# Experts' gate and up products as three fp32r passes over split weights in a three-layer perceiver block

### What is the reference?

```python
def cross_attention(query, context, mask, Wq, bq, Wkv, bkv, Wout, bout, num_heads):
    ...
    scores = jnp.einsum('bhid,bhjd->bhij', q, k) * scale
    scores = jnp.where(mask[:, None, None, :], -jnp.inf, scores)
    attn = jax.nn.softmax(scores, axis=-1)
    out = jnp.einsum('bhij,bhjd->bhid', attn, v)
    ...

def _L0_ffn_ref(x, gate_w, wg, wu, wd, sg, su, sd):
    DIM, INTER, E, TOP_K = 256, 128, 8, 2
    ...
    scores = jax.nn.softmax(xf @ gate_w.T, axis=-1)
    _, idx = jax.lax.top_k(scores, TOP_K)
    weights = jnp.take_along_axis(scores, idx, axis=-1) * ROUTE_SCALE
    cw = cw.at[jnp.arange(N)[:, None], idx].add(weights)
    g = jnp.einsum('nd,efd->nef', xf, wg)
    u = jnp.einsum('nd,efd->nef', xf, wu)
    h = jax.nn.silu(g) * u
    y = jnp.einsum('nef,edf->ned', h, wd)
    routed = jnp.einsum('ned,ne->nd', y, cw)
    shared = jax.nn.silu(xf @ sg.T) * (xf @ su.T) @ sd.T
    return (routed + shared).reshape(B, S, D)

x = x + _L0_xattn_ref(_layernorm(x), ctx_1024, mask, ..., 16)      # 16 heads of 16, 4096 keys
x = x + _L0_attn_ref(_layernorm(x), ...)                           # gated linear recurrence
x = x + _L0_ffn_ref(_layernorm(x), ...)                            # 8 experts, top 2, and a shared one
```

### What does the change do?

The gate and up weights (gu, 256 x 2304) are cut into gu_high (cast to fp32r) and gu_low (the rest, written over gu) by GpSimd, behind its work on the seventh pair's maxima and ahead of that on the eighth's. The normalised activations get a high part (a second copy on ScalarE) and a low part (a subtraction on VectorE). Each group of gate and up products becomes high x high, high x low and low x high, and the first of these passes of group 0 stands ahead of the logits. The semaphore of the weights' load is its own.

```diff
@@ -184,7 +184,11 @@
         kp0 = sb("kp0", [P, 2, S], F32R, scope=keys)
         keys.close()
         last = ExitStack()
-        gu = sb("gu", [P, NC, GROUPS * 512 + 256], scope=last)
+
+        raw_gu = ExitStack()
+        gu = sb("gu", [P, NC, GROUPS * 512 + 256], scope=raw_gu)
+        raw_gu.close()
+        gu_low = sb("gu_low", [P, NC, GROUPS * 512 + 256], F32R, scope=last)
         wd = sb("wd", [P, E + 1, D], scope=last)
         ao_pad = sb("ao_pad", [P, HPB, D], scope=last)
         gT = sb("gT", [P, NC, E], scope=last)
@@ -231,6 +235,7 @@
         on = sb("on", [P, NQ, D], scope=ahead_of)
         onT = sb("onT", [P, NC, T], scope=ahead_of)
         rden = sb("rden", [P, NQ, H - 2], scope=ahead_of)
+        gu_high = sb("gu_high", [P, NC, GROUPS * 512 + 256], F32R, scope=ahead_of)
         ahead_of.close()
         sb("keys1", [P, 2 * S], scope=loop)
         kp = [kp0, kp1]
@@ -263,6 +268,8 @@
         yfT = sb("yfT", [P, NC, P], scope=rec)
         xn3 = sb("xn3", [P, D], scope=rec)
         xn3T = sb("xn3T", [P, NC, P], scope=rec)
+        xn3_high = sb("xn3_high", [P, NC, P], F32R, scope=rec)
+        xn3_low = sb("xn3_low", [P, NC, P], F32R, scope=rec)
         lg = sb("lg", [P, E], scope=rec)
         pr = sb("pr", [P, E], scope=rec)
         mx1 = sb("mx1", [P, 1], scope=rec)
@@ -280,7 +287,7 @@
         block = top.enter_context(nc.Block())
         NCK = 2 * NCH
         FILL = 16 * 2 * len(K_PARTS)
-        LATE = (8 + HPB) * 16
+        LATE = (7 + HPB) * 16
 
         def key_bank(c):
 
@@ -394,7 +401,7 @@
                     for q, c0, _ in FIRST_PIECES:
                         sp.wait_ge(sem(f"piece{q}_{c0}"), FILL)
                     sp.dma_start(gT[:, :, :], gateT.rearrange("(c p) n -> p c n", p=P)).then_inc(sem("late_loaded"), 16)
-                    sp.dma_start(gu[:, :, :], guT.rearrange("(c p) n -> p c n", p=P)).then_inc(sem("late_loaded"), 16)
+                    sp.dma_start(gu[:, :, :], guT.rearrange("(c p) n -> p c n", p=P)).then_inc(sem("gu_loaded"), 16)
                     sp.dma_start(wd[:, :, :], downT.rearrange("e f d -> f e d")).then_inc(sem("late_loaded"), 16)
                     sp.wait_ge(sem("ao_padded"), 1)
                     for hh in range(HPB):
@@ -512,6 +519,17 @@
                 pool.wait_ge(sem("consts"), 2)
                 pool.memset(ao_pad[:, :, :], 0.0).then_inc(sem("ao_padded"), 1)
 
+            def split_experts():
+
+                for i in range(SLOTS):
+                    pool.wait_ge(sem(f"slot_filled{i}"), FILL * 2)
+                pool.wait_ge(sem("gu_loaded"), 16)
+                for c in range(NC):
+                    pool.tensor_copy(gu_high[:, c, :], gu[:, c, :]).then_inc(sem("gu_parts"), 1)
+                pool.wait_ge(sem("gu_parts"), NC)
+                for c in range(NC):
+                    pool.tensor_tensor(gu_low[:, c, :], gu[:, c, :], gu_high[:, c, :].bitcast(F32), ALU.subtract).then_inc(sem("gu_parts"), 1)
+
             for pair in range(PAIRS):
                 split_max(pair)
                 if pair == 1:
@@ -519,6 +537,8 @@
                     constants()
                 if pair == 3:
                     last_constants()
+                if pair == PAIRS - 2:
+                    split_experts()
 
             inverse_root("ln2", NQ)
             tok_heads = lambda t, q: t[:, q, :].rearrange("p (h e) -> p h e", h=H)
@@ -873,17 +893,28 @@
                 m = transpose(ps[:, 3, c * P:(c + 1) * P], xn3[:, c * P:(c + 1) * P], ident[:, :])
             m.then_inc(sem("x_turned"), 1)
             keep_warm(WARM["copy"], 6)
+            def gate_up_part(i, x_part, w_part):
+                width = 256 if i == GROUPS else 512
+                for c in range(NC):
+                    m = pe.matmul(ps[:, i, 0:width], x_part[:, c, :], w_part[:, c, i * 512:i * 512 + width],
+                                  start=x_part is xn3_high and w_part is gu_high and c == 0, stop=x_part is xn3_low and c == NC - 1)
+                return m
+
+            def gate_up(i):
+                gate_up_part(i, xn3_high, gu_high)
+                gate_up_part(i, xn3_high, gu_low)
+                gate_up_part(i, xn3_low, gu_high).then_inc(sem("gu_done"), 1)
+
+            pe.wait_ge(sem("gu_parts"), 2 * NC)
             pe.wait_ge(sem("xT_ready"), NQ + 1)
+            gate_up_part(0, xn3_high, gu_high)
+            pe.wait_ge(sem("xT_ready"), NQ + 2)
             for c in range(NC):
                 m = pe.matmul(ps[:, 7, 0:E], xn3T[:, c, :], gT[:, c, :], start=c == 0, stop=c == NC - 1)
             m.then_inc(sem("logits"), 1)
-
-            def gate_up(i):
-                width = 256 if i == GROUPS else 512
-                for c in range(NC):
-                    m = pe.matmul(ps[:, i, 0:width], xn3T[:, c, :], gu[:, c, i * 512:i * 512 + width],
-                                  start=c == 0, stop=c == NC - 1)
-                m.then_inc(sem("gu_done"), 1)
+            gate_up_part(0, xn3_high, gu_low)
+            pe.wait_ge(sem("x3_low"), 1)
+            gate_up_part(0, xn3_low, gu_high).then_inc(sem("gu_done"), 1)
 
             def turn_hidden(i):
 
@@ -902,7 +933,6 @@
                     m = pe.matmul(ps[:, 7, 0:D], hT[:, e, :], wd[:, e, :], start=e == 0, stop=e == E)
                 return m
 
-            gate_up(0)
             gate_up(1)
             gate_up(2)
             gate_up(3)
@@ -1055,7 +1085,8 @@
             mixed(3)
 
             act.wait_ge(sem("x_turned"), NQ + 1)
-            copy(xn3T[:, :, :], ps[:, 3, 0:T].rearrange("p (c t) -> p c t", c=NC)).then_inc(sem("xT_ready"), 1)
+            for dst in (xn3_high, xn3T):
+                copy(dst[:, :, :], ps[:, 3, 0:T].rearrange("p (c t) -> p c t", c=NC)).then_inc(sem("xT_ready"), 1)
             act.wait_ge(sem("lg_shifted"), 1)
             act.activation(pr[:, :], lg[:, :], ACT.Exp).then_inc(sem("lg_exp"), 1)
 
@@ -1319,6 +1350,9 @@
             dve.tensor_scalar(xn3[:, :], x_sb[:, OWN, :], mv[:, 0, 0:1], None, ALU.subtract).then_inc(sem("ln3_centred"), 1)
             variance("ln3", 1)
             refine("ln3", rstd[:, 0:1], veps[:, 0:1], newt[:, 0:1])
+            dve.wait_ge(sem("xT_ready"), NQ + 2)
+            dve.tensor_tensor(xn3_low[:, :, :], ps[:, 3, 0:T].rearrange("p (c t) -> p c t", c=NC), xn3_high[:, :, :].bitcast(F32),
+                              ALU.subtract).then_inc(sem("x3_low"), 1)
 
 
             dve.wait_ge(sem("logits"), 1)
```

### What does the profiler show before the change?

The page is one execution under the profiler, slowest core; times in us unless marked ns, Lnnn a source line. Parts: engine busy times, 40 slices in busy tenths (PEclk is TensorE's granted clock), DMA queues, the critical chain, the costliest instruction groups (busy, mean ns, idle before and its releaser), DMA issues.

```text
span 282.3 us, 5964 instructions; the slowest of 8 cores (281.1 to 282.3 us)
## 1 busy us (share of the span) xinstructions
PE 270.0 (96%) x2430; PEld 168.5 (60%) x2430; DVE 214.3 (76%) x308; ACT 183.6 (65%) x243; POOL 42.5 (15%) x72
## 2 busy tenths in 40 slices
PE   6889999988999999999999999999999999998996
PEld 2468888766765555555565555555564655675554
DVE  3595588887999999899988999998986250577451
ACT  2465644422269887887889887888888777463141
POOL 7443437300005000002000000000000000106000
DMA  5645334220369852369986515500000000000000
GB/s 143 223 126 159 111 130 136 70 78 30 101 118 204 210 111 70 74 137 281 235 183 131 102 23 103 111 2 0 2 2 0 3 2 0 2 0 0 2 1 19
DMA packets 9883, 24.26 MB, mean 86 GB/s; under 512 B 3016, under 2 KB 5640, under 8 KB 8424
## 3 DMA queue, kind: packets, MB, share of 16 engines
q1 hardware_dynamic: 9568, 23.62, 34.1%
q10 hardware_dynamic: 288, 0.27, 0.5%
HBM read 10.93 MB, written 0.13 MB: 39 GB/s over the span
## 4 chain that ended last, share of the span: by engine, by line
PE 81%; DVE 10%; DMA 3%; ACT 3%; issue 2%; POOL 1%; SPq 0%; ACTq 0%; DVEq 0%
PE ps L670 21%; PE ps L603 17%; PE ps L656 12%; PE ps L573 8%; DVE pm L1139 7%; PE ps L586 7%; PE ps L548 3%; PE ps L884 3%; DMA ctx_raw<-in_ctxT 3%; PE ps L595 3%; PE ps L902 1%; ACT pT L1004 1%; PE ps L683 1%; PE ps L564 1%; PE ps L842 1%
## 5 line engine op out<-in xcount | busy, mean ns | idle before, releaser
L1139 DVE TENSOR_REDUCE pm<-ps 128x2 f32<-128x1024 f32 (+1 forms) x159 | 154.4, 1011 | 13.5 <-PE ps L603 11.9
L1004 ACT ACTIVATE pT<-ps 128x1024 f32<-128x1024 f32 x128 | 124.5, 1023 | 26.9 <-PE ps L656 23.8
L603 PE MATMUL ps<-kslot,qall 51*128 51x512 f32 x256 | 69.8, 456 | 2.9 <-DVE pm L1139 2.3
L670 PE MATMUL ps<-pT,vall 128*17 128x256 f32 x1024 | 70.5, 383 | 0.1
L656 PE MATMUL ps<-qall,kslot 51*128 51x256 f32 x512 | 57.4, 297 | 0.9 <-ACT pT L1004 0.7
L656 PEld LDWEIGHTS ps<-qall,kslot 51*128 51x128 f32 x512 | 44.5, 185 | 17.0 <-ACT pT L1004 7.5
L603 PEld LDWEIGHTS ps<-kslot,qall 51*128 51x128 f32 x256 | 29.3, 184 | 28.8 <-DVE pm L1139 19.4
L670 PEld LDWEIGHTS ps<-pT,vall 128*17 128x17 f32 x1024 | 22.0, 96 | 26.5 <-issue 7.7
L476 POOL CAST mt<-nm 128x4 fp32r<-128x4 f32 x8 | 1.5, 190 | 150.2 <-DVE nm L1145 150.2
L937 ACT ACTIVATE kp<-ps,cols 128x512 fp32r<-128x512 f32 x16 | 11.0, 689 | 18.3 <-PE ps L573 18.3
L924 ACT ACTIVATE vall<-ps 128x512 f32<-128x512 f32 x16 | 9.9, 621 | 16.0 <-PE ps L586 16.0
(11 more groups left out here) (202 smaller groups left out, 256.8 us busy)
## 6 DMA issues: line engine op xcount, KB each, us to landing
kslot<-kp SPq DMA_DIRECT2D x72, 128.0 KB, 4.0
ctx_raw<-in_ctxT SPq DMA_DIRECT2D x8, 512.0 KB, 4.2
kslot<-kp SPq DMA_DIRECT2D x42, 64.0 KB, 2.4
gu<-in_guT SPq DMA_DIRECT2D x1, 2304.0 KB, 13.8
wd<-in_downT SPq DMA_DIRECT2D x1, 1152.0 KB, 14.4
kslot<-kp SPq DMA_DIRECT2D x12, 32.0 KB, 1.9
bc<-in_rows SPq DMA_DIRECT2D x1, 288.0 KB, 3.9
wlast<-in_wlast SPq DMA_DIRECT2D x1, 258.0 KB, 6.4
```

What stands on the lines that cost most here:

```text
L603: return pe.matmul(ps[:, bank, :], qall[rows, pair, qt * P:(qt + 1) * P], kslot[half_slot(pair, kc // 4)][rows, kc % 4 * CH:(kc % 4 + 1) * ...
L670: m = pe.matmul(ps[32 * i:32 * i + HD + 1, 7, 0:T], vall[:, 2 * pair + i // 2, 2 * u + i % 2, :], pT[s % PROBS][:, i, :], start=u == 0, st ...
L1004: act.activation(pT[s % PROBS][:, :, :], ps[:, score_bank(s):score_bank(s) + 2, :].rearrange("p a (j t) -> p (a j) t", j=2), ACT.Exp, scal ...
L1139: dve.tensor_reduce(pm[:, g0:g0 + blocks], ps[:, bank:bank + blocks, :], AX.X, ALU.max).then_inc(sem("unit_read"), 1)
```

### How long did it take before?

| | before |
|---|---|
| median of 3 runs | 285.56 us (285.14 to 286.85) |
| profiled execution | 284.0 us, span 282.3 us |
| PE busy | 270.0 us (96%) |
| DVE busy | 214.3 us (76%) |
| ACT busy | 183.6 us (65%) |
| POOL busy | 42.5 us (15%) |
| granted TensorE clock | 1.00 on all cores |

### What did the forecast say?

TensorE, running without a pause at the end, was taken as the bound: 1.5 us from four groups of 512 columns plus 0.15 us from the 256-column group, about 1.6 us off, gave 284.0 us, range 283.2 to 285.5 us.

### Faster or slower?

New time over old: 0.9932, so faster.

The changed kernel takes 283.22 us (median of 10 runs, 282.46 to 284.85) against 285.44 us for the kernel before, run beside it on the same chip. The ratio is 0.9932 with a 95% interval of 0.9908 to 0.9956: 0.7% faster, about 1.9 us. Some executions are slower as a whole, up to 317.6 us for the kernel before; they are left out of every ratio, interval and mean here, while the medians are over all runs. The profiled execution's time is 284.85 us. Its slowest core, core 7, had a span of 283.1 us, its core 2 one of 279.1 us.

What follows compares the result with a forecast made beforehand.

Steps and rivals of the forecast that it cites:

- The sum: End of the program, gate and up products: 1.5 + 0.15 = about 1.6 us comes off.
- the group of 256 columns: Last gate and up group: at half of both pitches, it saves another 0.15 us.
- The fp32r products: Experts' four groups of 512 columns: 24 x 0.228 = 5.5 us after the change.
- the fp32 groups: Experts' four groups of 512 columns before the change: four matmul instructions each, about 7.0 us together.
- the prediction's own rule: Experts' group of 256 columns: priced at half of both pitches of a 512-column group, saving 0.15 us.
- The first pass ahead of the logits: Experts' part: the first two new products precede the logits, so the router's chain starts about 0.46 us later.
- the router's chain: Experts' part: starts about 0.46 us later, yet ends before TensorE turns the first hidden tiles.
- GpSimd's work: Behind the seventh pair's maxima: casts and subtractions, 16.2 us in a 20.81 us gap, ending some 4 us early.
- the rival: Pairs' maxima: GpSimd slows VectorE ten per cent over 16 us or overruns 3 us; about 288.6 us, chance 0.06.

### Why was the prediction right, and which of its terms were off?

The prediction said 284.0 us with a range of 283.2 to 285.5 us, faster by 1.6 us, all of it at the end. Measured were 283.22 us against 285.44 us, about 1.9 us less (0.4% to 0.9% faster). The direction, the place and the mechanism were right. The sum gave 0.2 us too much: it priced the new products too low and left out a later start. The measured time lies only 0.02 us inside the range. A second measurement of the same kernel gave 284.07 us, so that the first one still fell inside is in part luck.

**The main cause.** The experts' gate and up products stand where TensorE works without a pause up to the end, and three fp32r passes are shorter there than one fp32 product. The logits and the four groups of 512 columns together took 7.40 us before (266.23 to 273.63 us) and take 6.10 us after (265.13 to 271.23 us). With the logits put back ahead of all passes, the 24 fp32r matmuls of the four groups stand in one piece and take 5.65 us, where the sixteen fp32 instructions took 6.95 us: 1.30 us less in either way. Another 0.17 us is gained between the two transposes around the group of 256 columns, and 0.08 us is lost because the first matmul starts 0.53 us behind the copy and not 0.45. That is 1.30 + 0.17 - 0.08 = 1.39 us, and from the copy of the activations to the last operation the trace has 13.80 us before and 12.41 us after. No other stretch from the sixth pair on differs by more than 0.02 us, and in the repeated measurement the span of the median core was 281.53 us before and 280.10 us after, 1.43 us less.

**The fp32r products were mis-sized.** The prediction priced all 24 at one pitch, 0.228 us from start to start, taken from the key projections (the two rows it named are 0.22 us apart, and over four steps, from 39.17 to 40.08 us, it is 0.2275): 5.5 us. They took 5.65 us: 0.56 us for the first two and 0.231 us each from there. The slow start could have been read from the key projections of the kernel before, where the second matmul starts 0.34 us behind the first:

```profile
38.83 0.50 PE L573 MATMUL ps<-ctx_high,wk_high 128*128 128x512 f32 x1
39.17 0.40 PE L573 MATMUL ps<-ctx_low,wk_high 128*128 128x512 f32 x1
39.40 0.39 PE L573 MATMUL ps<-ctx_high,wk_low 128*128 128x512 f32 x1
```

Nothing that was run tells why the pitch behind it is some 0.004 us longer in the experts' part. The smaller terms: the fp32 groups took 6.95 us and not about 7.0, the later start of 0.08 us was not in the sum, and the group of 256 columns gave 0.17 us where the sum had 0.15. By the prediction's own rule, half the gain of one group of 512, that term would have been 0.19 us. Together these make the tail 1.4 us shorter and not 1.6.

**The first pass ahead of the logits.** The prediction counted on no gain from it and expected the router's chain to start 0.46 us later. Both hold: VectorE reads the logits 1.62 us behind the copy where it was 1.16, and with the logits ahead of all passes the tail is 12.39 us as well. TensorE has the same work to do in either order, and does not wait for the router in either.

**The router's chain stays hidden, but barely.** The prediction said that it ends before TensorE turns the first hidden tiles. In the changed kernel VectorE starts on them at 269.48 us and TensorE turns the first two at 271.23 us. With the products of the activations' low part left out, the eight matmuls of 512 columns that come off ahead of this transpose are worth some 1.9 us, but it came only 1.09 us sooner (5.54 us behind the copy and not 6.63), with TensorE idle for 0.61 us ahead of it. About 2.1 us of matmuls taken away shortened the tail by 1.2 us only.

**GpSimd's work is free.** The prediction estimated 16.2 us in a gap of 20.8 us; it is 14.4 us, of which the casts are 4.2 (they were put at 5.4, from a copy with another access pattern) and the subtractions 10.2. With the split alone and the fp32 products kept, the time was 0.998 of the kernel before's (0.995 to 1.001) and the median core's span 281.56 us against 281.53; with the subtractions left out of the changed kernel, the pairs of heads stood as far apart as ever (21.29 us). VectorE's reductions for the maxima last 1.82 us for two beside the split, as before. The prediction's own evidence for this was thinner than it read: of the two reductions of 46.03 to 48.38 us, only the last 1.09 us had GpSimd's subtraction (from 47.29 us) beside it. The split is the fuller test. So the rival, that long GpSimd passes slow VectorE, falls for this stage, where VectorE reads PSUM. The Trainium skill, page "GPSIMD Engine Reference", section "Specifications", says that GpSimd shares its SBUF ports with VectorE and contends with those instructions of VectorE that run in a 2-port performance mode or have two SBUF inputs. By that rule reductions from PSUM have nothing to lose, and the trace agrees (1.82 us in both kernels); it also shows the other side of it, below.

**Why 1.9 and not 1.4 us.** The metric is the slowest core, and how slow that one is varies from run to run. In the repeated measurement, cores of the kernel before whose granted clock was under 0.996 had a mean span of 283.91 us, the others 281.40 us. How many of the eight cores had such a clock differs from run to run. The slowest core of a run averaged 283.32 us for the kernel before, 281.77 for the changed kernel, 281.26 with the logits ahead of all passes and 282.82 with the split alone: that is half a microsecond between pairs of kernels whose median cores agree within 0.05 us. The 1.4 us lie inside the measured interval (0.9951 against 0.9908 to 0.9956). In four of the seven profiled executions the slowest core was one that had lost clock between 12 and 16 us, far ahead of the split and of the products. That the other 0.5 us is such scatter is the reading that the median cores bear out; the first measurement has no per-core record of the kernel before beside it, so for that one it stays argued.

### What carries over to other kernels?

Price three fp32r passes from starts, not from durations: each matmul lasts 0.39 us in the rows, but they follow each other every 0.23 us, so six of them (1.4 us) are shorter than the four instructions of an fp32 product over the same 512 columns (1.74 us). Such a gain is worth its full size only where TensorE is the engine that all others wait for, and only up to the next chain: here that chain lay 1.1 us behind, which is how much sooner TensorE could turn the first hidden tiles when a pass was left out. A split of weights rode for nothing in a gap of GpSimd's while VectorE beside it read PSUM. And a change of half a per cent is read from one stretch of every core rather than from the slowest core's time.

### What did the runs show of the hardware that was not expected?

Where a core's first load of the context lands late, it loses more than the delay. In the profiled execution of the changed kernel, core 7 cast its first piece of the context 1.20 us later than core 2, behind the load, and its subtraction took 0.46 us longer (below). These make up 1.66 of the 1.67 us by which its first key projection starts later, and TensorE was idle for 1.82 us ahead of it, which it was not on core 2. ScalarE on core 7 and on core 2:

```profile
8.78 1.06 ACT L954 ACTIVATE ctx_high<-ctx_raw 128x1024 fp32r<-128x1024 f32 x1 [4.21 <-DMA ctx_raw<-in_ctxT]
7.58 1.06 ACT L954 ACTIVATE ctx_high<-ctx_raw 128x1024 fp32r<-128x1024 f32 x1 [2.88 <-DMA ctx_raw<-in_ctxT]
```

TensorE on core 7, then on core 2:

```profile
11.71 0.47 PE L593 MATMUL ps<-ctx_high,wk_high 128*128 128x512 f32 x1 [1.82 <-DVE ctx_low L1144]
12.01 0.40 PE L593 MATMUL ps<-ctx_low,wk_high 128*128 128x512 f32 x1
...
13.10 0.63 PE L593 MATMUL ps<-ctx_high,wk_low 128*128 128x512 f32 x1
13.53 0.63 PE L593 MATMUL ps<-ctx_high,wk_high 128*128 128x512 f32 x1
...
16.36 0.40 PE L593 MATMUL ps<-ctx_low,wk_high 128*128 128x512 f32 x1
```

```profile
10.04 0.47 PE L593 MATMUL ps<-ctx_high,wk_high 128*128 128x512 f32 x1
10.35 0.40 PE L593 MATMUL ps<-ctx_low,wk_high 128*128 128x512 f32 x1
```

From about 12.8 us the pitch on core 7 is 0.43 us where it was 0.23, and the granted clock of 12 to 16 us is 0.59, so most of that stretch ran at the lower level, 1.2 GHz; behind 16 us the pitch is 0.24 us and the clock 0.98 again. Core 7 reached the sixth pair's maxima at 175.87 us, core 2 at 171.87.

The idle time and the drop go together in all seven profiled executions, 56 cores. On six cores TensorE was idle for 1.82 to 3.29 us ahead of the first key projection, and these six had a granted clock of 0.53 to 0.59 from 12 to 16 us; the other fifty, idle for 1.80 us at most, had 1.00 there. In each of the four executions that had such cores, one of them was the slowest. It is not the only way to the lower clock: cores 4 and 5 of the changed kernel's execution, with 1.21 us of idle time and with none, had 0.84 and 0.85 from 16 to 20 us, and core 7 fell again, to 0.86 and 0.83, between 32 and 40 us. What led to these is not known.

VectorE and GpSimd hindered each other where VectorE read two operands from SBUF. The same subtraction of 1024 columns on core 2, with GpSimd's copy already over, and on core 7, where it starts beside that copy (8.70 to 10.50 us):

```profile
8.67 1.23 DVE L1144 TENSOR_TENSOR ctx_low<-ctx_raw,ctx_high 128x1024 fp32r<-128x1024 f32 x1 [3.25 <-ACT ctx_high L954]
```

```profile
9.87 1.69 DVE L1144 TENSOR_TENSOR ctx_low<-ctx_raw,ctx_high 128x1024 fp32r<-128x1024 f32 x1 [4.58 <-ACT ctx_high L954]
```

It takes 1.23 us alone and 1.69 us there. GpSimd can be the one that loses. In these two cases it was the one that started second: on core 7 of the changed kernel (first two lines) the third copy starts 0.01 us ahead of the subtraction and keeps its 0.64 us, and the subtraction takes 1.69 us; on core 7 of the kernel before (last two lines) the subtraction starts 0.01 us ahead and keeps its 1.23 us, and the copy takes 1.72 us.

```profile
9.86 0.64 POOL L457 COPY wqx<-wq_sb 128x512 f32<-128x512 f32 x1
9.87 1.69 DVE L1144 TENSOR_TENSOR ctx_low<-ctx_raw,ctx_high 128x1024 fp32r<-128x1024 f32 x1 [4.58 <-ACT ctx_high L954]
9.72 1.23 DVE L1113 TENSOR_TENSOR ctx_low<-ctx_raw,ctx_high 128x1024 fp32r<-128x1024 f32 x1 [3.73 <-ACT ctx_high L924]
9.73 1.72 POOL L450 COPY wqx<-wq_sb 128x512 f32<-128x512 f32 x1
```
